# Two of VectorE's steps in the first edge stage of a graph network change places

### What is the reference?

```python
sums = jax.ops.segment_sum(edge_feats, idx_dst, num_segments=n_nodes)
counts = jax.ops.segment_sum(jnp.ones((edge_feats.shape[0],)), idx_dst, num_segments=n_nodes)
mean_edge = sums / jnp.maximum(counts, 1.0)[:, None]
out = jnp.concatenate([node_feats, mean_edge, global_feats[batch]], axis=1)
h = jnp.einsum('ni,oi->no', out, W)
return jax.nn.softplus(h) - jnp.log(2.0)
# the second layer: attention over the same edges
scores = jnp.sum(q[dst] * k[src], axis=1) / jnp.sqrt(d)
exp = jnp.exp(jnp.clip(scores - max_per_dst[dst], -50.0, 50.0))
agg = jax.ops.segment_sum(v[src] * alpha[:, None], dst, num_segments=N)
return jax.nn.relu(agg @ Wp.T + bp + h)
```

### What does the change do?

In each group of the first stage VectorE reduces the last group's one-hot before it adds the turned sums of the group before that; until now it was the other way about. The same instructions run with the same waits.

```diff
                 for i in range(RING):
                     g = k * RING + i
                     make_onehot(i, group_cols(dst_w, g), g - RING + 1)
+                    if not first or i >= 1:
+                        sum_onehot((i - 1) % RING, g - 1, g - RING + 1)
                     if not first or i >= 2:
                         add_sums(i % 2, load_base(dve, g - 2), g - 2)
-                    if not first or i >= 1:
-                        sum_onehot((i - 1) % RING, g - 1, g - RING + 1)
```

### What did one profiled run look like?

The page is one execution under the profiler, slowest core; times in us unless marked ns, Lnnn a source line. Parts: engine busy times, 40 slices in busy tenths (PEclk is TensorE's granted clock), DMA queues, the critical chain, the costliest instruction groups (busy, mean ns, idle before and its releaser), DMA issues.

```text
span 2563.5 us, 40753 instructions
## 1 busy us (share of the span) xinstructions
PE 2168.8 (85%) x12275; PEld 2036.5 (79%) x12276; DVE 1382.2 (54%) x2492; ACT 633.5 (25%) x1460; POOL 1708.1 (67%) x1791
## 2 busy tenths in 40 slices
PE   1688885558888888999999999999999999999998
PEld 1576763348888888888888888888888888888888
DVE  2588886724444444555555555555555555555554
ACT  0622225412222222222222222222222222222221
POOL 2233335477777777777777777777777777777773
PEclk7799996655555555555555555555555555555555
DMA  7599990122222222222222222222222222222221
GB/s 152 209 353 334 333 339 16 35 53 54 54 53 53 53 55 53 58 57 57 57 58 57 57 57 57 57 57 57 57 57 58 57 57 57 57 57 57 58 57 29
DMA packets 129468, 226.76 MB, mean 88 GB/s; under 512 B 62006, under 2 KB 87771, under 8 KB 129435
## 3 DMA queue, kind: packets, MB, share of 16 engines
q0 software_dynamic: 51584, 105.75, 16.2%
q1 hardware_dynamic: 77851, 120.60, 14.6%
HBM read 219.83 MB, written 6.40 MB: 88 GB/s over the span
## 4 chain that ended last, share of the span: by engine, by line
POOL 52%; issue 24%; PE 10%; DMA 5%; DVE 3%; ACT 3%; DVEq 1%; SPq 1%; ACTq 0%; POOLq 0%
POOL rows L532 52%; PE pB L587 6%; DMA rows<-h_table,srcs 3%; DMA X<-in_x_dram 2%; PE pA L704 1%; DVE work L1122 1%; PE pD L753 1%; DVEq L357 1%; ACT onehot L877 1%; ACT rows L963 0%; ACT onehot L848 0%; PE pC L604 0%; SPq L370 0%; PE pD L610 0%; DMA h_table<-rows 0%
## 5 line engine op out<-in xcount | busy, mean ns | idle before, releaser
L532 POOL DMA_INDIRECT rows<-h_table,srcs x1612 | 1523.0, 945 | 515.9 <-issue 515.9
L753 PEld LDWEIGHTS pD<-work,rows 128*128 128x128 f32 x3224 | 747.5, 333 | 6.6 <-DVE work L1355 1.3
L753 PE MATMUL pD<-work,rows 128*128 128x56 f32 x3224 | 730.6, 402 | 1.1 <-DVE work L1355 1.1
L704 PE MATMUL pA<-ident,rows 128*128 128x128 f32 x1612 | 462.9, 430 | 217.9 <-DMA rows<-h_table,srcs 214.1
L1008 ACT ACTIVATE work<-pA 128x512 f32<-128x512 f32 x496 | 256.4, 517 | 1570.4 <-PE pA L704 1540.2
L704 PEld LDWEIGHTS pA<-ident,rows 128*128 128x128 f32 x1612 | 315.9, 239 | 253.8 <-issue 212.8
L727 PE MATMUL pB<-QK,work 128*128 x1612 | 358.7, 418 | 0.7 <-ACT work L1008 0.7
L727 PE MATMUL pC<-QK,work 128*128 x1612 | 356.7, 420 | 0.7 <-ACT work L1008 0.7
L727 PEld LDWEIGHTS pB<-QK,work 128*128 128x128 f32 x1612 | 354.1, 333 | 1.1 <-issue 1.1
L727 PEld LDWEIGHTS pC<-QK,work 128*128 128x128 f32 x1612 | 351.3, 333 | 1.1 <-issue 1.1
L481 POOL TENSOR_TENSOR work<-work 128x336 f32<-128x336 f32 x124 | 111.2, 897 | 258.6 <-DVE work L1122 258.6
(11 more groups left out here) (154 smaller groups left out, 1583.5 us busy)
## 6 DMA issues: line engine op xcount, KB each, us to landing
rows<-in_edge_attr_dram SPq DMA_DIRECT2D x124, 832.0 KB, 6.5
rows<-h_table,srcs POOLq DMA_INDIRECT x1612
X<-in_x_dram SPq DMA_DIRECT2D x1, 3125.0 KB
h_table<-rows SPq DMA_DIRECT2D x10, 312.5 KB
work<-h_table SPq DMA_DIRECT2D x25, 125.0 KB
out_dram<-work SPq DMA_DIRECT2D x25, 125.0 KB
srcs<-in_src_dram SPq DMA_DIRECT2D x124, 6.5 KB, 1.7
QK<-in_dst_dram SPq DMA_DIRECT2D x1, 799.5 KB, 12.8
```

Of the source, the lines that this page charges most:

```text
L532: pool.indirect_dma_start(out=rows[:, slot, j, :], out_offset=None, in_=h_table, in_offset=bass.IndirectOffsetOnAxis(ap=srcs[:, slot, j:j ...
L704: mm = pe.transpose(pA[:, 0, a * P:(a + 1) * P], rows[:, rows_slot, j, :], ident[:, :])
L753: mm = pe.matmul(agg_ps, rows[:, rows_slot, j, :], probs[:, j, :], start=(j == 0), stop=(j == J - 1))
```

### How fast was the old version?

| | before |
|---|---|
| median of three executions | 2566.17 us (2564.38 to 2567.34) |
| the profiled execution's own time | 2565.67 us |
| its span | 2563.5 us |
| busy: TensorE matmul | 2168.8 us, 85% |
| busy: GpSimd | 1708.1 us, 67% |
| busy: VectorE | 1382.2 us, 54% |
| busy: ScalarE | 633.5 us, 25% |
| bytes moved by transfers | 226.76 MB, mean 88 GB/s |

### Did it help?

The edit hardly moved the run time (-0.44%).

The changed kernel took 2553.39 us (median; 2551.42 to 2556.56) against 2565.83 us before in the same comparison: a ratio of 0.9956, 95% interval 0.9942 to 0.9971, or 12.4 us less (7 to 15). The profiled execution's span fell by 11.0 us, from 2563.5 to 2552.5 us.

The account below looks back on a forecast made before the run. TensorE sets the first stage's pace mostly, held up by VectorE once in four groups. 0.33 us in 25 rounds is 8.3 us, plus 1 or 2 us, less later landings: 8 us taken, so 2558 us, range 2553 to 2567.

Parts of the forecast that it names:

- The mechanism: First stage: the sum falls into VectorE's 1.36 us wait before the addition, so the next one-hot comes about 0.8 us sooner.
- the main term: First stage, 25 rounds with node work: TensorE's 0.33 us wait for VectorE's one-hot goes each round, 8.3 us.
- the swaps in the other groups: Groups with turned sums already ready: the addition comes one sum later, but its readers are two groups on; no gain counted.
- The rounds without node work: The three rounds before the 25 with node work: may give 1 or 2 us more.
- its deduction: Some of the gain may be lost to later landings of the transfers, so 8 us is taken.
- a second one: The term for the three rounds before those with node work: 1 or 2 us more.
- later landings: Transfers in the first stage, queues 0.92 busy at 332 GB/s, must follow 3.3% faster; some gain may be lost.
- The way to slower: Later addition holds TensorE's turning two groups on by some 0.3 us a round, 9 us, about 2575 us; slower 0.07.

### Why was the prediction right?

The forecast was 2558 us within 2553 to 2567, and faster; measured were 2553.4 us, 12.4 us less than before. The mechanism was right; the time lies at the lower edge of the range, because the main term was too small.

- **The main cause.** VectorE works its instructions in order. In the third group of each round it reached an addition whose input TensorE had not yet turned, and stood there 1.36 us; the sum behind it had all its inputs by then. In the trace of before GpSimd's pairs for that sum ended at 240.47 + 0.90 = 241.37 us, VectorE had done the third one-hot at 242.53, and the sum began at 244.33, behind the addition. The next one-hot stood behind the sum, and TensorE waited for it. With the sum first, the sum runs inside the wait, and the one-hot follows the addition at once. A round of four groups went from 10.12 to 9.72 us, 25 times: 10.1 us. The Trainium skill, "TensorE: Matmul & The Clock Gate", in the section on the array's architectural detail, states that VectorE's queue is strictly first in, first out; the trace agrees, with the 1.8 us from 242.53 to 244.33 in which the ready sum did not start.
- **That it is this place and no other is shown.** With the new order in the third group alone the kernel took 2556.6 us (ratio 0.9967), a round 9.78 us; with the new order in the three other groups and not in the third it took 2568.6 us (ratio 1.0015). And work added beside the sum is paid in one order and not in the other: a second sum of 0.81 us lengthened a round from 10.12 to 10.86 us in the old order, and left it at 9.72 us in the new.
- **The term that was mis-sized.** The prediction took 0.33 us a round, TensorE's idle before the fourth group, and 25 rounds, 8.3 us. A round gave 0.41 us, and 0.40 us of it lies at that place: from the start of the third group's sums to the start of the fourth's it was 2.35 us before and is 1.95 us now. The idle is smaller than that because the profile counts it from the end of the instruction before; where TensorE does not wait, its next sums start some 0.07 us before that end (270.13 against 269.90 + 0.30 = 270.20 us in the changed kernel). With the new order in the third group alone the round gained only 0.34 us. That this is so near the idle is chance: it is 0.40 us at this place less 0.07 us that was lost again before the next first group. There the swaps in the other groups count, which the prediction put at nothing: with them that loss is gone.
- **The rounds without node work** were to give 1 or 2 us. In the trace they gave nothing: a round takes 8.73 us after (126.91 to 135.64 us, from one first one-hot to the next) and took 8.73 us before (127.48 to 136.21). TensorE's first turning of ScalarE's `h1`, which follows them, came 0.56 us sooner, at 139.55 instead of 140.11 us, but the first of these one-hots was already 0.57 us sooner; that the change did this is not shown. In these rounds TensorE waits for VectorE's one-hots in both kernels. From 115 to 137 us VectorE stood 1.1 us for turned sums before; after, these waits are gone and it stands 1.1 us at the turn from one round to the next. One wait took the other's place.
- **Luck in the sum.** Before its deduction the prediction's sum was 9.3 to 10.3 us, and the trace's gain ahead of the second layer was 10.8 us, 10.1 of it in the rounds with node work. They come so near because a main term that was too small stood beside a second one that did not come.
- **The loads held nothing back.** The prediction took a little off for later landings. The transfers went from 332 to 350 GB/s and from 0.92 to 0.95 busy between 240 and 280 us, and no wait of TensorE for edge rows appears between 200 and 360 us.
- **The way to slower,** that the later addition would hold TensorE's turning two groups on, did not come: between 200 and 360 us no wait of TensorE for an addition appears.
- **What stays open.** The trace accounts for 11.0 us of span, the median for 12.4; the interval, 7 to 15 us, holds both.

### What carries over to other kernels?

On an engine that works in order, look for an instruction that waits and, behind it, one whose inputs are ready and which the next step of the engine that sets the pace stands behind: let the ready one go first, and its cost falls into the wait. Read the worth of it per round and not per instruction, from the distance between the starts of the waiting engine's work: here its idle was 0.33 us, and the distance fell by 0.40. Test the place by doubling the moved work: as long as it fits into what is left of the wait (0.92 us here), it should cost nothing in the new order and nearly all of it in the old. Where the engine that was rearranged set the pace itself, in the rounds without node work, the same exchange gave nothing.

### What did the runs show of the hardware?

Where VectorE's loop turns from one round to the next, an idle of 0.36 us before the next one-hot shows in the new order, after a last addition of 0.21 us; in the old order, with a sum of 0.85 us in that place, none shows. The profile puts it down partly to GpSimd's pairs and partly to nothing. That it is the price of the loop's turn, hidden only behind an instruction long enough, is argued from its place and not shown by a run of its own. In the changed kernel TensorE does not wait for it in the rounds with node work between 200 and 360 us; in a round without, the one-hot behind it began at 126.91 us and TensorE waited 0.47 us for that one-hot. With the new order in all but the third group a round was 0.16 us longer than before, at the place where this idle stands, and that kernel was slower than before (2568.6 us, ratio 1.0015).
